# Constant matmuls at three places of a four-layer network, later exponentials, and another split of work in its MLPs

**Profile.** How to read it: one execution, slowest core, us unless ns; L and a number is a source line. 1 busy time by engine, 2 the same in 40 slices (tenths; PEclk the granted TensorE clock), 3 DMA queues, 4 the chain that set the end, 5 groups by cost and what they waited for, 6 DMA issues and landing times. The chain is left out here.

```text
span 627.4 us, 15517 instructions; the slowest of 8 cores (619.0 to 627.4 us)
## 1 busy us (share of the span) xinstructions
PE 568.4 (91%) x5667; PEld 510.9 (81%) x5667; DVE 466.7 (74%) x660; ACT 365.6 (58%) x507; POOL 363.5 (58%) x224
## 2 busy tenths in 40 slices
PE   6969989999999999999999999988998676888886
PEld 5548989999999999999999999965787455566565
DVE  1677989999899999888888887856671585163645
ACT  3777686578667557656755774453764533353244
POOL 1039979999999999999999998210101321002010
PEclk9979989999999999999999999999998989999999
DMA  8100000000000000000000000074000000081000
GB/s 240 39 1 1 2 2 1 2 2 2 2 2 2 1 2 2 2 1 2 3 1 2 3 2 1 2 245 157 1 2 18 2 4 5 1 266 72 2 2 17
DMA packets 2521, 17.44 MB, mean 28 GB/s; under 512 B 784, under 2 KB 1168, under 8 KB 1936
## 3 DMA queue, kind: packets, MB, share of 16 engines
q1 hardware_dynamic: 2448, 16.45, 8.0%
HBM read 16.19 MB, written 0.26 MB: 26 GB/s over the span
## 5 line engine op out<-in xcount | busy, mean ns | idle before, releaser
L776 PE MATMUL l_banks<-l_vs,l_wgt_t 128*128 128x88 f32 x2304 | 346.7, 260 | 0.4
L776 PEld LDWEIGHTS l_banks<-l_vs,l_wgt_t 128*128 128x128 f32 x2304 | 345.0, 192 | 1.3 <-issue 1.1
L936 POOL TENSOR_TENSOR l_wgt<-l_hx,l_hy 128x1024 f32<-128x1024 f32 x144 | 313.6, 2199 | 20.7 <-PE l_banks L758 16.1
L758 PE MATMUL l_banks<-cst,l_wgt 128*128 128x128 f32 x1152 | 312.5, 273 | 2.7 <-ACT l_wgt_t L866 2.7
L866 ACT ACTIVATE l_wgt_t<-l_banks 128x1024 f32<-128x1024 f32 x144 | 147.4, 1024 | 114.7 <-PE l_banks L776 112.2
L758 PEld LDWEIGHTS l_banks<-cst,l_wgt 128*128 128x128 f32 x1152 | 203.3, 177 | 3.5 <-issue 3.5
L1036 DVE TENSOR_TENSOR l_picked<-l_banks,l_pick 128x704 f32<-128x704 f32 x144 | 127.2, 883 | 33.2 <-PE l_banks L776 32.1
L1042 DVE TENSOR_REDUCE l_core<-l_picked 128x8 f32<-128x792 f32 x128 | 123.4, 965 | 0.0
L1004 DVE TENSOR_TENSOR l_hx<-l_om,cst 128x1152 f32<-128x1152 f32 (+1 forms) x32 | 48.5, 1519 | 0.0
L848 ACT ACTIVATE l_hx<-l_hx 128x1152 f32<-128x1152 f32 (+1 forms) x32 | 36.7, 1147 | 4.0 <-DVE l_hx L1004 3.6
L853 ACT ACTIVATE l_hx<-l_hx 128x1152 f32<-128x1152 f32 (+1 forms) x32 | 36.6, 1144 | 0.2
(11 more groups left out here) (411 smaller groups left out, 788.7 us busy)
## 6 DMA issues: line engine op xcount, KB each, us to landing
bands<-in_bands SPq DMA_DIRECT2D x1, 6144.0 KB, 21.9
conv<-in_conv SPq DMA_DIRECT2D x1, 4096.0 KB, 19.5
late<-in_late SPq DMA_DIRECT2D x1, 2496.0 KB, 13.6
conv<-in_conv SPq DMA_DIRECT2D x1, 1024.0 KB, 6.4
x<-in_x SPq DMA_DIRECT2D x2, 256.0 KB, 4.2
cst<-in_cst SPq DMA_DIRECT2D x1, 374.5 KB, 8.4
early<-in_early SPq DMA_DIRECT2D x1, 344.0 KB, 5.7
rows<-in_rows SPq DMA_DIRECT2D x1, 344.0 KB, 6.4
```

The source lines that it names most:

```text
L758: last = pe.transpose(flip[n % 2][:, p, :], wgt[:, n % 3, p].rearrange("t r x -> t (r x)"), const(cst, "ident"))
L776: last = pe.matmul(val[n % 2][:, p, 0:SC], wgt_t[:, n % 2, p, :], vs[:, g].rearrange("p c k -> p (c k)"), start=True, stop=True)
L936: pool.tensor_tensor(wgt[:, n % 3], hx[:, i % 2, u * UP:(u + 1) * UP, :].unsqueeze(2).broadcast_to([P, UP, STRIP, W]), hy[:, i % 2, u * UP ...
```

**Starting point.**

- time before, median of 3 runs: 630.46 us (628.01 to 630.75)
- the profiled execution: 628.97 us; span of its slowest core 627.4 us
- spans of the eight cores: 619.0 to 627.4 us
- busy share of the span: PE 91%, PEld 81%, DVE 74%, ACT 58%, POOL 58%

**Computes.**

```python
# layer 0: deformable convolution, then an MLP
xn = ln(xh, ln1_g, ln1_b)
xproj = xn @ inp_w + inp_b
x1 = depthwise_conv_3x3(xn, dw_w) + dw_b
x1 = gelu(ln(x1, dwln_g, dwln_b))
offset = x1 @ off_w + off_b
m = softmax((x1 @ mask_w + mask_b).reshape(B, H, W, G, P), axis=-1)
core = dcnv3_core(xproj, offset, m)            # bilinear samples, weighted by m
xh = xh + core @ out_w + out_b
xh = xh + (gelu(ln(xh, ln2_g, ln2_b) @ mlp_w1 + mlp_b1) @ mlp_w2 + mlp_b2)
# layer 1: attention of all 1024 positions, x = gamma * attention + x
# layer 2: window attention with a 9 x 9 depthwise convolution, then the same MLP form
# layer 3: attention on patches, then the same MLP form
```

**Modification.** Matmuls of a tile of ones are issued ahead of the first transfer, and `keep_busy` is called at three further places: behind the first LayerNorm, behind the second one, and at the end of layer 1. In layer 0 the exponentials of tiles 2 to 7 come behind unit 13 in place of unit 10 (HU is 9). In the MLPs the first products land in five banks in turn, where each block had one of four; and ScalarE takes the high part of the first three blocks of the second half, which VectorE took.

```diff
--- before.py
+++ after.py
@@ -375,10 +375,10 @@
         hid = ph.sb("hid", [P, 2, MT, size])
         hs = [ph.sb(f"hid_{part}", [P, 2, MT, size], F32R) for part in ("high", "low")]
 
-        up = [banks[:, i, 0:size] for i in (4, 5, 6, 0)]
+        up = [banks[:, i, 0:size] for i in (4, 5, 6, 0, 3)]
         down = [banks[:, i, 0:size] for i in (7, 1)]
-        names = ("x_high", "x_low", "up_ready", "gelu_done", "hid_high", "hid_low", "down_ready", "added")
-        x_high, x_low, up_ready, gelu_done, hid_high, hid_low, down_ready, added = (ph.sem(s) for s in names)
+        names = ("x_high", "x_low", "up_ready", "gelu_done", "hid_high", "hid_high_act", "hid_low", "down_ready", "added")
+        x_high, x_low, up_ready, gelu_done, hid_high, hid_high_act, hid_low, down_ready, added = (ph.sem(s) for s in names)
 
         with nc.Block() as block:
             @block.sync
@@ -403,9 +403,10 @@
             @block.tensor
             def _(pe):
                 def rise(n, m):
-                    if n:
-                        pe.wait_ge(gelu_done, (n - 1) * MT + m + 1)
-                    three_products(pe, up[m], [w[:, m * P:(m + 1) * P] for w in w1], [v[:, n, :] for v in xs], True, True).then_inc(up_ready, 1)
+                    at = n * MT + m
+                    if at >= len(up):
+                        pe.wait_ge(gelu_done, at - len(up) + 1)
+                    three_products(pe, up[at % len(up)], [w[:, m * P:(m + 1) * P] for w in w1], [v[:, n, :] for v in xs], True, True).then_inc(up_ready, 1)
 
                 def fall(n, m):
                     pe.wait_ge(hid_low, n * MT + m + 1)
@@ -438,16 +439,20 @@
             def _(act):
                 def gelu(n, m):
                     act.wait_ge(up_ready, n * MT + m + 1)
-                    act.activation(hid[:, n, m, :], up[m], ACT.Gelu, bias=column(vecs, b1, m)).then_inc(gelu_done, 1)
+                    act.activation(hid[:, n, m, :], up[(n * MT + m) % len(up)], ACT.Gelu, bias=column(vecs, b1, m)).then_inc(gelu_done, 1)
 
                 ph.table(act, ACT.Sqrt, const(cst, "ident", 0, 1))
                 norm.square(act, 0)
                 norm.gains(act, 0)
                 norm.root(act, 0)
                 ph.table(act, ACT.Gelu, const(cst, "ident", 0, 1))
-                for n in range(2):
-                    for m in range(MT):
-                        gelu(n, m)
+                for m in range(MT):
+                    gelu(0, m)
+                for m in range(MT):
+                    gelu(1, m)
+                    if m < MT - 1:
+                        act.wait_ge(gelu_done, MT + m + 1)
+                        act.activation(hs[0][:, 1, m, :], hid[:, 1, m, :], ACT.Copy).then_inc(hid_high_act, 1)
 
             @block.vector
             def _(dve):
@@ -459,9 +464,12 @@
                     dve.scalar_tensor_tensor(xs[1][:, n, :], normed[n], ahead.shift, xs[0][:, n, :], ALU.add, ALU.subtract).then_inc(x_low, 1)
 
                 def hidden(n, m):
-                    dve.wait_ge(gelu_done, n * MT + m + 1)
-                    dve.tensor_copy(hs[0][:, n, m, :], hid[:, n, m, :]).then_inc(hid_high, 1)
-                    dve.wait_ge(hid_high, n * MT + m + 1)
+                    if n == 0 or m == MT - 1:
+                        dve.wait_ge(gelu_done, n * MT + m + 1)
+                        dve.tensor_copy(hs[0][:, n, m, :], hid[:, n, m, :]).then_inc(hid_high, 1)
+                        dve.wait_ge(hid_high, MT + 1 if n else m + 1)
+                    else:
+                        dve.wait_ge(hid_high_act, m + 1)
                     dve.tensor_tensor(hs[1][:, n, m, :], hid[:, n, m, :], hs[0][:, n, m, :], ALU.subtract).then_inc(hid_low, 1)
 
                 def add(n):
@@ -619,6 +627,7 @@
 
         padded = ph.sb("padded", [P, H + 2, W + 2])
         base = ph.sb("base", [P, 2, GP])
+        idle = ph.sb("idle", [P, TILE])
         stage = ph.sb("stage", [P, (H + 2) * W])
         dw = ph.sb("dw", [P, T])
         feat = ph.sb("feat", [P, T])
@@ -636,9 +645,9 @@
         projected = [banks[:, i, 0:min(per_bank, NS - n * per_bank) * C].rearrange("p (k c) -> p k c", c=C) for n, i in enumerate((2, 6, 7))]
         places = [banks[:, t // 2 + t % 2 * PARTS, 0:3 * GP] for t in range(NT)]
         names = ("cleared", "diag_built", "begun", "tap_done", "conv_ready", "dw_done", "staged", "projected_ready", "biased", "edges", "base_ready", "bias_ready",
-                 "om_ready", "om_read", "opening_dx", "opening_abs", "opening_hx")
+                 "om_ready", "om_read", "opening_dx", "opening_abs", "opening_hx", "idle_ready")
         (cleared, diag_built, begun, tap_done, conv_ready, dw_done, staged, projected_ready, biased, edges, base_ready, bias_ready,
-         om_ready, om_read, opening_dx, opening_abs, opening_hx) = (ph.sem(s) for s in names)
+         om_ready, om_read, opening_dx, opening_abs, opening_hx, idle_ready) = (ph.sem(s) for s in names)
 
         def rows_of(t, at, count):
             return t[:, at * W:(at + count) * W].rearrange("c (h w) -> c h w", w=W)
@@ -713,8 +722,12 @@
                         pe.wait_ge(norm2.done, t // 2 + 1)
                         pe.matmul(places[t], feat[:, t * TILE:(t + 1) * TILE], weight(mats, "L0_offmask_w", 0, 3 * GP), start=True, stop=True).then_inc(om_ready, 1)
 
+                pe.wait_ge(idle_ready, 1)
+                for _ in range(9):
+                    pe.matmul(banks[:, 7, 0:TILE], idle[:, :], idle[:, :], start=True, stop=True)
                 pe.wait_ge(loads.first, 16)
                 norm1.on_pe(pe, lambda n: (loads.x[n * PART // CH], 16))
+                keep_busy(pe, banks[:, 3, 0:2 * P], cst[:, 0:2 * P], 2)
                 pe.wait_ge(diag_built, len(pe_taps))
 
                 pe.wait_ge(norm1.done, PARTS)
@@ -744,6 +757,7 @@
                     norm2.variance(pe, n)
                 for n in range(2, PARTS):
                     norm2.spreads(pe, n)
+                keep_busy(pe, banks[:, 3, 0:2 * P], cst[:, 0:2 * P], 5)
                 offsets(range(NT // 2, NT))
 
                 def turn(n, p):
@@ -869,7 +883,7 @@
                     act.wait_ge(loads.late, 2 * 16)
                     act.activation(split.parts(m)[0], split.whole(late, m), ACT.Copy).then_inc(w_high, 1)
 
-                others = {HU + 1: lambda: located.exponentials(act, 1)}
+                others = {HU + 4: lambda: located.exponentials(act, 1)}
                 others.update(zip((0, 1, 7, 8), located.act_steps(act, 1, om_read)))
                 others.update((n, lambda m=m: high_weights(m)) for m, n in enumerate(range(2 * TU + 1, 2 * TU + 1 + split.count)))
                 def opening():
@@ -971,6 +985,7 @@
                     dve.tensor_tensor(vs[:, :, :, k:k + count].rearrange("p g c k -> p k g c"), projected[n].rearrange("p k (g c) -> p k g c", c=GC),
                                       row(rows, "L0_inp_b").rearrange("p (g c) -> p g c", c=GC).unsqueeze(1).broadcast_to([P, count, G, GC]), ALU.add).then_inc(biased, 1)
 
+                dve.memset(idle[:, :], 1.0).then_inc(idle_ready, 1)
                 dve.wait_ge(loads.first, 16)
                 dve.wait_ge(loads.vecs, 16)
                 for t in pe_taps:
@@ -1243,6 +1258,7 @@
                 values(NG - 1, 0)
                 nextnorm.spreads(pe, 0)
                 values(NG - 1, 1)
+                keep_busy(pe, flip[:, 1].rearrange("p k t -> p (k t)"), idle_w, 5)
 
             @block.vector
             def _(dve):
```

**After the run.** The edit saved 1.2% of the run time.

The kernel with the change took 622.57 and 621.07 us; against the kernel before, the ratio is 0.9875, with a 95% interval of 0.983 to 0.9921: 1.25% faster, 7.9 us of 630.46. The profiled execution took 622.57 us.

What follows compares the result with a forecast made beforehand. A chain through all layers sets the end, with TensorE binding the sampling units; 1.6 + 1.5 + 2.0 + 1.3 + 3.3 = 9.7 us, taken as 8.5 off 630.46: 622 us, range 616 to 627.5.

Steps and rivals of the forecast that it cites:

- the opening: Ahead of the sampling units: 1.6 us from the first convolution and 1.5 us from the later offsets.
- 1.2 had been held back: Whole kernel: some of the 9.7 us sum would be given back in later waits, so 8.5 us was taken.
- the counted term: First convolution: eight passes fall from 5.57 to 3.9 us; VectorE waited 1.62 us for them, so 1.6 us gained.
- the uncounted one: Normalisation ahead of the first convolution: may gain more; no size given.
- The later offsets: Ahead of the units: 5.39 us against 3.2 at the faster pace; slow new matmuls may return 0.7, leaving 1.5 us.
- The exponentials: Layer 0's units: three units later ScalarE's wait is gone, but load and exponentials still delay an evacuation; 2.0 us gained.
- Behind layer 1: Two TensorE passes of 1.127 us behind layer 1 would take 0.48; 1.3 us gained.
- The MLPs: Three casts of 420 ns leave VectorE per MLP: 2.5 us for two wide ones, 0.8 for the third; 3.3 us.
- the fifth bank: MLPs: it only lets TensorE start sooner; no gain counted.

Runs made afterwards that it cites:

- the four partial kernels: Changed kernel without layer 0's constant matmuls, with exponentials back behind unit 10, with the MLPs of before, or without layer 1's constant matmuls: ratios 0.990, 0.9905, 0.9889, 0.9877.
- the kernel with 95 of them: Changed kernel without the two constant matmuls behind the first LayerNorm, with 95 matmuls of 64 columns added in layer 1: 639.29 us.

**Why the prediction was right, and where its steps missed.**

The forecast was 8.5 us off 630.46, to 622 us; the ratio of 0.9875 makes it 7.9. The main cause of the gain is that constant matmuls in layer 0 keep TensorE at its faster pace, 3.8 us; the later exponentials (2.1) and the lighter MLPs (3.0) come next, and 2.4 us were handed back in a stage whose code the change does not touch. That the total came so close is in part luck. The terms of the forecast add up to 9.7 us and the stages that gained to 9.5, but the opening brought 0.8 more than its term, layer 1 and the MLPs 0.9 less, and 2.4 us were lost where 1.2 had been held back.

**The opening: right cause, the counted term too large, the uncounted one larger.** The forecast took 1.6 us from the wait of VectorE for the convolution, as if every core were like the slowest one, and named a further gain in the normalisation without counting it. Before, five of the eight cores already ran the eight passes of the convolution in 3.67 us, and the other three took 5.4 to 5.7; after, all took 3.67, and the mean gained 0.7 us. The convolution began 1.7 us earlier in the mean, which is the uncounted part, so that the second LayerNorm started 2.4 us earlier. Core 7 shows the uncounted part. Kernel before, timeline of TensorE:

```profile
4.83 2.04 PE L242 MATMUL l_banks<-x,cst 128*128 128x256 f32 x4 [4.83 <-DMA x<-in_x]
...
9.57 3.59 PE L247 MATMUL l_banks<-cst,l_squares 128*128 128x32 f32 x16 [0.28 <-ACT l_squares L259]
```

Kernel after:

```profile
1.48 3.65 PE L727 MATMUL l_banks<-l_idle 128*128 128x128 f32 x18 [1.48 <-DVE l_idle L988]
4.96 1.03 PE L242 MATMUL l_banks<-x,cst 128*128 128x256 f32 x4
...
9.70 2.18 PE L247 MATMUL l_banks<-cst,l_squares 128*128 128x32 f32 x16 [0.92 <-ACT l_squares L259]
```

The nine matmuls of ones, 18 passes, fill the time until x is there, and the first real passes run at 0.26 us each where they ran at 0.51. Not on every core: in the mean the four took 1.5 us in place of 2.0, and on the slowest core of the changed kernel the sixteen passes of the variance (L247) still took 3.59 us.

The Trainium skill says why filler of this kind helps, in "TensorE: Matmul & The Clock Gate", Part 1: half rate is the default, and activity releases it. These rows agree: at the same place of the program the passes take half the time behind the filler.

**The later offsets: the size right, by luck.** They were to fall from 5.4 to 3.2 us, with 0.7 handed back if the five new matmuls ran slow; 1.5 in sum. They took 3.14 us on five of eight cores, at a granted clock of 1.00, and 4.83 on the other three, at 0.65, a mix of the two levels 0.50 and 1.00; before, they took 4.82 to 5.56 at 0.56 to 0.65. The mean fell by 1.5 us. The new matmuls lay in time in which TensorE had been idle and delayed nothing, so nothing was handed back; three cores stayed slow instead, and that both make 1.5 is luck.

**Both together: the 3.8 us.** With all constant matmuls of layer 0 taken out, the first transposes started at 47.62 us, as before the change (47.64), and not at 43.84: the whole 3.8 us are theirs. It is not the chance of one execution: over all kernels that were run, the first transposes started at 42.9 to 44.1 us in the mean in the five with filler ahead of x and ahead of the later offsets, and at 47.6 to 47.8 in the three without. Yet without these matmuls the mean span rose by only 1.3 us, as the window attention became 2.0 us shorter (below) and the units 0.5.

**The exponentials: right.** The forecast was 2.0 us; the 144 units took 2.06 less. With the exponentials put back behind unit 10, ScalarE waited 2.73 us for VectorE again, TensorE stood for 2.34 behind it, and the units took 3.3 us more than with the change. Where the units started as late as before, in the kernel without layer 0's constant matmuls, the later place made them 2.5 us shorter (351.2 to 348.6); with the earlier start they take 349.1, so that start costs 0.5 us of it.

**Behind layer 1: sized too large.** The forecast took 1.3 us from the two passes of 1.127 us, as if every core were like the slowest one; and even there the two passes kept TensorE busy for 2.0 us before and 1.1 after, 0.9 less. Three of the eight cores before took 13.1 us for the projections and one 15.0, the other four 12.0 to 12.1; after, all took 12.0 to 12.1. The mean gained 0.72 us. With only these matmuls taken out the projections took 12.31, two cores slow again: there they were worth 0.2. Over all kernels that were run, ten of 24 core traces without these matmuls took 13 us or more, and none of 40 with them.

**The MLPs: the sum nearly right, the terms wrong.** Three casts of 420 ns were to leave each wide MLP, 1.26 us each, and 0.8 the last. The wide ones gained 0.85 and 0.84, the last one 1.27. In the wide MLP VectorE now waits for TensorE ahead of its first addition. Timeline of layer 0's MLP after, slowest core:

```profile
421.08 0.75 DVE L479 SCALAR_TENSOR_TENSOR x<-l0m_banks,vecs,x 128x512 f32<-128x512 f32 x1 [0.70 <-PE l0m_banks L337]
```

Before, the same addition did not wait:

```profile
425.69 0.74 DVE L471 SCALAR_TENSOR_TENSOR x<-l0m_banks,vecs,x 128x512 f32<-128x512 f32 x1
```

So part of what the casts free is spent on that wait. With the MLPs of before put back, 2.6 of the 3.0 us returned; of the last one's 1.27, 0.35 did not, and why was not tried. How much the fifth bank does by itself was not tried.

**What the forecast left out: 2.4 us in the window attention.** It held back 1.2 us for later waits without saying where. The stage of layer 2 whose code did not change went from 50.11 to 52.49 us. TensorE stops there at most once in 250 to 254 of its matmuls and weight loads, counted from the program's start, and the 74 that the change adds ahead put the stops on other work. The kernel before with 74 instructions more and nothing else took 52.89 us in this stage; the changed kernel with the count moved on to the next full distance took 50.71. Over all kernels that were run, the five whose count is moved on by 64 or 74 took 51.4 to 52.9 us, and the three whose count is that of before, 10 more or a full distance more took 50.1 to 50.7. So where the stops fall costs time, also in a kernel with neither the earlier start nor the change's own matmuls.

How much of the 2.4 us it costs is less sure, as the time that TensorE spends at its lower clock (a granted clock of 0.50) changes too. It was 13.2 us of the stage in the mean before and 19.2 with the change; it went from 13.2 to 15.4 where the stops were moved, and from 19.2 to 14.9 where they were put back. The changed kernel with the MLPs of before separates the two: its stops lie as with the change, its time at the lower clock was 13.2 us, as before, and the stage took 51.4. So with the clock alike the moved stops cost about 1.3 us (the two means have standard errors of 0.3 and 0.6). Whether they also bring the longer time at the lower clock stays open.

No run changed how instructions are fetched, but the traces tie the stops to it. In the 30 us from 500 of the kernel before, core 0, the profile has seven transfers on the instruction queue:

```profile
GB/s 0 0 0 0 0 0 0 0 22 0 0 0 0 22 0 0 0 22 11 0 0 0 22 0 11 0 0 22 0 0 0 0 22 0 0 0 0 22 0 0
...
q8 instruction: 7, 0.11, 1.7%
```

That is 16 KB each. The first row is the same stretch in slices of 0.75 us, in which each 22 is one such transfer beginning. Each begins 2.2 to 2.9 us ahead of the end of one stop. On all eight cores of that kernel, 46 of the 72 places of this stage at which 256 instructions are full bring a stop of 0.5 to 2.2 us, and every one of the 46 ends 1.2 to 1.6 us after a transfer has landed. At the 304 such places in the rest of the program TensorE does not stop (no gap there is over 0.4 us). The Trainium skill gives the same block, in "Runtime: NRT & Kernel Launch", Instruction fetch mechanics: refills of 16 KiB, 256 instructions. The distance of the stops agrees. The Trainium skill also calls the cost of crossing a block mostly hidden, in the same section. The 304 places agree; in this stage of short matmuls 46 of 72 crossings were not hidden, and the measurement decides.

The whole-kernel ratios of the four partial kernels lie between 0.9877 and 0.9905, and their intervals overlap; what tells them apart are the stages of the traces, each taken from one execution's eight cores.

**What to carry to other kernels.**

Filler matmuls in the time in which TensorE waits for data or for another engine pay where the passes behind them ran at half pace: look for the same shape at two speeds in the timeline, on all cores, since each core falls at other places. Put work that waits for a busy engine a few units later in an in-order queue, where its input is ready. And when instructions are added ahead of a stage of many short matmuls, compare that stage too: its instruction stops move, and here that stage took back a quarter of the gain (2.4 us of the 9.5 that the other stages gained).

**What the runs showed of the hardware.**

The column of the granted clock did not show the slow start. Stretch of the kernel before, core 7 (busy time of PE, PEld, DVE, ACT, POOL, then PEclk, DMA share, GB/s):

```profile
18.00:24.00 6.00, 5.99 (x14) 2.97 (x15) 3.50 (x9) 6.00 (x10) 0.00 (x0) 1.00 0.02 8
```

It says 1.00, while the eight 512-column passes of the convolution, begun at 18.01 us, took 5.57 us, 0.70 each; with the change the same eight took 3.67. The pace of one shape had to be read from its durations there.

Matmuls of 64 columns were far from cheap as padding. The group in the kernel with 95 of them, core 1:

```profile
L1246 PE MATMUL l_flip<-L_mlp_w_high 128*128 128x64 f32 x95 | 17.4, 363 | 0.0
```

17.4 us for 95 is 0.18 us each. The granted clock fell in their midst, while TensorE did nothing else. Two stretches of the same core (columns as above):

```profile
434.00:436.00 2.00, 2.00 (x20) 1.96 (x18) 0.59 (x3) 1.38 (x4) 1.23 (x1) 1.00 0.00 0
...
440.00:442.00 2.00, 2.00 (x12) 2.00 (x11) 0.00 (x0) 0.00 (x0) 0.00 (x0) 0.50 0.00 0
```

It stayed at 0.50 until they were over, so this filler did not keep TensorE at its faster pace.
